# Reordering the head ends and the expert-weight splits of an attention and mixture-of-experts layer

## The edit

Three things. At a head's end the four reciprocals are issued first, and the four broadcasts with their follow-up work after them. In the expert stage, the loads, casts and subtractions of the next expert's weights stand in program order right behind the accumulation of the current expert's first token tile (they stood behind its last), and across the border of the two groups too; the waits for a PSUM tile name the accumulation that freed it. The residual add of the second LayerNorm moves from VectorE to GpSimd. Matmuls, loads and stores keep their number and sizes.

```diff
                                   linv[64:65, qt * 512:qt * 512 + 512],
                                   av_ps[qt][64:65, :]))(),
                               waits=[(s2av, p.cur(s2av))], inc=s2li)
-                        wt_b = [(s2li, p.cur(s2li))]
+                    li_base = p.cur(s2li)
+                    for qt in range(4):
+                        wt_b = [(s2li, li_base - 3 + qt)]
                         p.add("tensor",
...
-                    ew_marks = []
+                    order = [(g, e) for g in range(2) for e in range(E)]
+                    marks = {}
+                    smarks = {}
+                    slot_free = {0: 0, 1: 0, 2: 0}
+
+                    def sched_loads(eli):
+                        e_i = order[eli][1]
+                        for ci in range(8):
+                            n = st.setdefault("n4", 0)
+                            st["n4"] = n + 1
+                            if eli > 0 or ci >= 2:
+                                wt = [(s4wl, p.cur(s4wl) - 1)]
+                            else:
+                                wt = [(s4wl, gwt_done), (s4gt, 8)]
+                            p.dma("gpsimd",
+                                  (lambda e_i=e_i, ci=ci, n=n:
+                                   lambda e: e.dma_start(
+                                       wst4[n % 2][:, :],
+                                       ew_d[e_i, ci * 128:(ci + 1) * 128,
+                                            :]))(),
+                                  waits=wt, inc=s4w[n % 2])
+                            wt_h = [(s4w[n % 2], p.cur(s4w[n % 2]))]
+                            if ci == 0 and eli >= 2:
+                                wt_h.append((s4t, marks[eli - 2]))
+                            p.add("scalar",
+                                  (lambda eli=eli, ci=ci, n=n:
+                                   lambda e: e.copy(
+                                       ew_h[eli % 2][:, ci * D:(ci + 1) * D],
+                                       wst4[n % 2][:, :]))(),
+                                  waits=wt_h, inc=s4wh)
+                            p.add("vector",
+                                  (lambda eli=eli, ci=ci, n=n:
+                                   lambda e: e.tensor_sub(
+                                       ew_l[eli % 2][:, ci * D:(ci + 1) * D],
+                                       wst4[n % 2][:, :],
+                                       ew_h[eli % 2][:, ci * D:(ci + 1) * D]
+                                   ))(),
+                                  waits=[(s4wh, p.cur(s4wh))], inc=s4wl)
+                        smarks[eli] = p.cur(s4wl)
...
-                            wt = [(s4wl, gT_done)]
-                            if p.cur(s4c) >= 2:
-                                wt.append((s4c, p.cur(s4c) - 2))
+                            wt = [(s4wl, gT_done),
+                                  (s4c, slot_free[tc % 3])]
                             if grp > 0:
-                                wt.append((s4s2, p.cur(s4s2)))
+                                wt.append((s4s2, 8 * grp))
                             p.add("tensor", mk_bias(), waits=wt, inc=s4t)
...
                         for e_i in range(E):
-                            eli = len(ew_marks)
-                            for ci in range(8):
...
-                            split_mark = p.cur(s4wl)
-
-                            for tc in tcs:
+                            eli = grp * E + e_i
+                            if eli == 0:
+                                sched_loads(0)
+                            split_mark = smarks[eli]
+
+                            for (ti, tc) in enumerate(tcs):
...
                                       waits=[(s4wl, split_mark),
-                                             (s4c, p.cur(s4c) - 2)],
+                                             (s4c, slot_free[pb])],
                                       inc=s4t)
...
+                                slot_free[pb] = p.cur(s4c)
+                                if ti == 0:
+                                    marks[eli] = None
+                                    if eli + 1 < len(order):
+                                        sched_loads(eli + 1)
+                            marks[eli] = p.cur(s4t)
...
-                            p.add("vector",
+                            p.add("gpsimd",
                                   (lambda tc=tc, pb=pb, sl=sl:
                                    lambda e: e.tensor_add(
                                        s2b[pb][:, :],
...
```

More of the change, by code:

```diff
@@ L1134, in build @@
                     gT_done = p.cur(s4wl)
-                    ew_marks = []
+                    order = [(g, e) for g in range(2) for e in range(E)]
[36 more added lines that the diff above has]
+                        smarks[eli] = p.cur(s4wl)
+                    ln2_done = {}
                     for grp in range(2):
@@ L1171, in build @@
                                   waits=[(s4t, p.cur(s4t))], inc=s4c)
+                            slot_free[tc % 3] = p.cur(s4c)
                         for e_i in range(E):
-                            eli = len(ew_marks)
-                            for ci in range(8):
[L1176 to L1199, removed]
-                                p.add("vector",
[L1201 to L1208, removed]
@@ L1209, in build, with mk_exp @@
-                            split_mark = p.cur(s4wl)
-                            for tc in tcs:
+                            eli = grp * E + e_i
[3 more added lines that the diff above has]
+                            for (ti, tc) in enumerate(tcs):
                                 pb = tc % 3
                                 sl = tc % 8
-                                def mk_exp(e_i=e_i, tc=tc, pb=pb, eli=eli):
+                                def mk_exp(eli=eli, tc=tc, pb=pb):
@@ L1247, in build @@
                                       waits=[(s4wl, split_mark),
-                                             (s4c, p.cur(s4c) - 2)],
+                                             (s4c, slot_free[pb])],
                                       inc=s4t)
                                 p.add("vector",
-                                      (lambda e_i=e_i, tc=tc, pb=pb, sl=sl:
+                                      (lambda eli=eli, tc=tc, pb=pb, sl=sl,
+                                              e_i=e_i:
                                        lambda e: e.scalar_tensor_tensor(
@@ L1259, in build @@
                                       waits=[(s4t, p.cur(s4t))], inc=s4c)
-                            ew_marks.append(p.cur(s4t))
+                                slot_free[pb] = p.cur(s4c)
[4 more added lines that the diff above has]
+                            marks[eli] = p.cur(s4t)
                         experts_done = p.cur(s4c)
@@ L1332, in build @@
                                   waits=[(s4o, p.cur(s4o))], inc=s4od[pb])
+                        ln2_done[grp] = p.cur(s4s2)
                     final_od = (p.cur(s4od[0]), p.cur(s4od[1]))
```

## The program it belongs to

```python
q = (x @ Wq + bq).reshape(B, S, H, Dh); k = ...; v = ...; r = (x @ Wr + br).reshape(B, S, H, Dr)
q = concatenate([q, r], -1); k = concatenate([k, r], -1)      # B, S, H = 4, 4096, 16; Dh + Dr = 64 + 32
attn = softmax(einsum('bqhd,bkhd->bhqk', q * scale, k))
out = einsum('bhqk,bkhd->bqhd', attn, v).reshape(B, S, 1024) @ Wo + bo
x = layernorm(x + out)
logits = einsum('bsd,ed->bse', x, gate_w) + gate_b            # 8 experts, the best 2 are kept
gate_score = softmax(where(top2, logits, -inf))
expert_out = einsum('bsd,edo->bseo', x, expert_w) + expert_b  # expert_w: 8 x 1024 x 1024
x = layernorm(x + einsum('bseo,bse->bso', expert_out, gate_score))
```

## Baseline

| what | value |
|---|---|
| time, median of 5 runs (lowest to highest) | 8362.73 us (7636.65 to 8476.39) |
| the profiled execution's own time | 7629.5 us |
| its span on the slowest core | 7627.9 us |
| TensorE matmul busy | 5811.0 us, 76% |
| VectorE busy | 3115.2 us, 41% |
| ScalarE busy | 1648.6 us, 22% |
| GpSimd busy | 324.1 us, 4% |
| moved by DMA | 259.81 MB, mean 34 GB/s |
| longest lines of the chain that ended last | expert matmuls L1236 18%, weight loads 3% |

### One profiled run, no edit

One profiled execution on the slowest core, in us unless ns is written; L12 is line 12 of the kernel. 1 busy time (PEld: TensorE's weight loads), 2 busy tenths in 40 slices (PEclk: granted clock), 3 DMA queues, 4 the chain that ended last, 5 costly groups with the idle time before them and its releaser, 6 DMA issues. The chain is left out here.

```text
span 7627.9 us, 71621 instructions; the slowest of 8 cores (7598.9 to 7627.9 us)
## 1 busy us (share of the span) xinstructions
PE 5811.0 (76%) x25512; PEld 2584.0 (34%) x25512; DVE 3115.2 (41%) x3500; ACT 1648.6 (22%) x2639; POOL 324.1 (4%) x572
## 2 busy tenths in 40 slices
PE   4789887938888888889988888876557787487774
PEld 2333333414333333334433333332223333133332
DVE  2111212215666666666666666663331111311112
ACT  2222222213333333333332323221100000100000
POOL 1111111200000000000000000000000000000000
PEclk9889888869888888889988888888768898698887
DMA  3332332210000000000000000001101101201111
GB/s 89 51 56 50 55 54 67 65 29 27 19 19 19 19 19 16 11 16 16 17 19 19 19 19 19 1 20 50 50 23 44 40 27 45 66 27 40 44 33 47
DMA packets 70757, 259.81 MB, mean 34 GB/s; under 512 B 11266, under 2 KB 11394, under 8 KB 67282
## 3 DMA queue, kind: packets, MB, share of 16 engines
q0 software_dynamic: 43392, 140.81, 7.5%
q1 hardware_dynamic: 27026, 114.43, 4.9%
HBM read 183.24 MB, written 71.96 MB: 33 GB/s over the span
## 5 line engine op out<-in xcount | busy, mean ns | idle before, releaser
L647 PE MATMUL scp<-q,k 97*128 97x512 bf16 x6144 | 1449.0, 387 | 138.2 <-DMA v<-vscr 137.7
L664 ACT ACTIVATE p<-scp 128x1024 f32<-128x1024 f32 x1024 | 1048.5, 1024 | 2289.5 <-PE scp L647 2283.2
L622 PE MATMUL avp<-p2h,v 128*65 128x512 bf16 x4096 | 1327.0, 386 | 80.2 <-DVE p2l L677 80.2
L677 DVE TENSOR_TENSOR p2l<-p,p2h 128x2048 bf16<-128x2048 f32 x512 | 1173.8, 2293 | 53.4
L1236 PE MATMUL epp<-ewh,at_h 128*128 128x512 bf16 x2048 | 792.3, 387 | 433.8 <-DVE ewl L1202 433.8
L673 DVE CAST p2h<-p 128x2048 bf16<-128x2048 f32 x512 | 628.2, 1227 | 961.4 <-ACT p L664 961.4
L647 PEld LDWEIGHTS scp<-q,k 97*128 97x128 bf16 x6144 | 607.7, 99 | 912.6 <-issue 220.6
L622 PE MATMUL avp<-p2l,v 128*65 128x512 bf16 x2048 | 792.5, 387 | 0.0
L1236 PE MATMUL epp<-ewl,at_h 128*128 128x512 bf16 x2048 | 791.4, 386 | 0.0
L1236 PE MATMUL epp<-ewh,at_l 128*128 128x512 bf16 x2048 | 790.3, 386 | 0.0
L622 PEld LDWEIGHTS avp<-p2h,v 128*65 128x65 bf16 x4096 | 460.9, 113 | 650.8 <-issue 282.2
(11 more groups left out here) (162 smaller groups left out, 4332.2 us busy)
## 6 DMA issues: line engine op xcount, KB each, us to landing
wst<-ew POOLq DMA_DIRECT2D x128, 512.0 KB, 4.2
k<-kscr SPq DMA_DIRECT2D x16, 1552.0 KB
v<-vscr SPq DMA_DIRECT2D x16, 1040.0 KB
xt<-x_kv SPq DMA_DIRECT2D x32, 512.0 KB, 8.1
kscr<-ev POOLq DMA_DIRECT2D x128, 128.0 KB, 2.6
q<-qscr SPq DMA_DIRECT2D x16, 776.0 KB
vscr<-vst_h POOLq DMA_DIRECT2D x8, 1040.0 KB, 14.7
vscr<-vst_l POOLq DMA_DIRECT2D x8, 1040.0 KB, 26.7
```

The source lines that it names most:

```text
L622: last = e.matmul(av_ps[qt][0:65, :], v2[pb][:, va * VL + kc * 65: va * VL + kc * 65 + 65], b[:, qt * 512:qt * 512 + 512], start=(kc == 0 ...
L647: last = e.matmul(sps[:, qi * 512:qi * 512 + 512], k2[pb][0:97, ka * S + kc * 128: ka * S + kc * 128 + 128], q2[pb][0:97, qa * SQ + qt * 5 ...
L664: lambda e: e.activation(p32[pp][:, half * 1024: half * 1024 + 1024], sps[:, :], AF.Exp, scale=SCALE))(),
L677: (lambda pp=pp: lambda e: e.tensor_sub(p_l[pp][:, :], p32[pp][:, :], p_h[pp][:, :]))(),
```

## On the chip

Change in run time: -7.4%.

| | before | after |
|---|---|---|
| median of the runs counted (lowest to highest) | 8193.66 us (7636.65 to 8577.42), 10 runs | 7067.32 us (7055.72 to 7123.18), 6 runs |
| the undisturbed runs among them | 7636.65, 7642.03 and 7645.30 us | all six |
| ratio, undisturbed runs | 1 | 0.9264, 95% interval 0.9215 to 0.9313 |
| span of the profiled execution, slowest core | 7627.9 us | 7121.5 us (cores 2 to 5 at a lower clock in the projections) |

In some executions of either kernel a pair of cores or more is granted a lower clock for part of the time (0.81 where the others show 1.00), and the run is longer by it, as seven of the ten runs before and seven of eight further runs after were (7360.96 to 8074.38 us, the eighth 7043.79), so the two medians do not compare, the ratio is one of undisturbed runs, and the stage times are read from cores that were not touched.

A forecast was written before the change was run, and what follows sets the result against it. The prediction took TensorE's standstills at head ends and in the expert stage as what the change acts on: 7638 - 190 - 440 + 24, about 7030 us, made 7040 by small stalls; range 6930 to 7210 us, eight times in ten.

The forecast's parts named there:

- main cause: Expert stage: next expert's splits behind the first tile's accumulation remove 15 of 16 TensorE waits, 15 x 29.5, about 440 us.
- the head ends: Attention, 16 head ends: reciprocals first let broadcasts and next scores run beside VectorE, about 12 us each, 190 us in all.
- three more tiles: Expert stage: three PSUM tiles keep TensorE running during VectorE's stall, about 10 us a tile, 30 us against 27.
- 10 us in reserve: Expert stage: small stalls, as 27 us and a semaphore against 30 us is tight, move about 7030 to 7040 us.
- expert term: Expert stage: 15 waits of 27.1 us vanish, each with some 2.4 us of half-clock restart, about 440 us.
- The add on GpSimd: Final normalization: moving the residual add frees nothing, loads stay behind stores; 1.5 us more, 16 times, 24 us lost.
- The way to no gain: Expert stage: unbroken matmuls get less clock, 0.69 would give back 590 us, about 7630 us; chance within 2%: 0.02.

## Looking back

### Why the prediction held in the main, and the step that failed

The forecast was 7040 us, 6930 to 7210, counted from 7638 us, about what the undisturbed runs before took (7636.65 to 7645.30), and not from the median of 8362.73 us shown before; the median came out at 7067 us, and the ratio of undisturbed runs at 0.9264. The direction, the main cause and the range held. One term was clearly mis-sized, the head ends.

**Main cause: the splits of the next expert's weights stood behind the last accumulation in VectorE's order, and TensorE waited for them; now they stand behind the first.** The forecast put 440 us on it: 15 waits of 27.1 us and 2.4 us of slow restart each. Of 421 to 434 us of such waits, 26 to 27 are left. With nothing but the splits put back to the end of an expert, the kernel took 0.9805 of the time before, lowest 7483.76 us, and its expert stage 1862 to 1884 us, where the kernel before had 1864 to 1881; with the splits early it takes 1447 us. That stage gained 425 us net, with some 10 us lost inside it to the slower add at the border of the groups, so the splits gave about 435 us.

**Why it could be hidden.** The forecast said that three PSUM tiles let TensorE run three more tiles, 30 us, while VectorE is held up for 27, and it kept 10 us in reserve for small stalls. The splits hold VectorE for 24.5 us, the three tiles take 31.1 (3 x 10.36), the PSUM tile that TensorE needs next is free some 4 us early, and no stall appears; the 10 us of reserve were not needed. With two PSUM tiles and all else the same, TensorE waited 110.3 us for accumulations and the expert stage was 143 us longer. So a third of the expert stage's gain hung on a buffer that the diff does not touch.

**The step that failed: "about 12 us a head ... about 190 us in all" for the head ends; measured, 164 us.** The forecast added up the waits that VectorE would lose, 2.61 + 3 x 2.25 us for the broadcasts and 2.77 us for the next scores, and they are gone: the next head's first cast comes 12.6 us earlier. But it took the earlier scores as pure gain. With the scores done early TensorE stands idle for 8.8 us until VectorE has finished the old head and split the new one's first block, its clock falls to the lower level, and the next head's first value product takes 5.0 us where it took 2.6. From the third cast on the gain is 10.2 us a head. Attention gained 154 us and the stretch behind the last head 10, together 164; with the old head end put back alone, attention was 3349 to 3353 us again. With the gap filled by repeated score matmuls the value product took 2.6 us and attention became another 39 us shorter. The restarts, some 36 us over 15 heads, are more than the 26 us missing from this term; the rest of it came out some 10 us better than forecast. The forecast had used this very cost, 2.4 us for a restart, in its expert term, and did not ask whether the head end would make a new one.

The other terms missed by little and in both directions: 5 us less from the splits, 5 us less lost to the add, 10 us of reserve not used. So the stages add up to 7058 us; that the median is 9 us above that was not traced to a stage.

**The add on GpSimd.** Forecast: 24 us lost in 16 adds, as the loads stay serial behind the stores; the 1.5 us more for one add was an estimate for which no row stood. Measured: 2336 ns against 1225, 1.1 us each, some 10 us at the border (a wait of 95 to 98 us, where it was 86 to 88) and 9 us in the tail. That the tiles stay serial shows in GpSimd's waits before these adds, 151.7 us for the loads of h1. So the move hid nothing, as forecast, and cost about 19 us; no run put the add back alone.

**The way to no gain.** The forecast feared that an unbroken stage is granted less clock, and its 0.69 was the clock at which nothing would be left of the gain; no dense stretch in the rows shows a clock as low. With the new expert stage behind the old head end all eight cores ran it at 1.00, apart from its start and the border of the groups. So the stage does not bring a lower clock by itself. In the profiled execution after, four of eight cores were at 0.81 towards its end, which made it 55 us longer on two of them and 12 to 15 us on the other two; the section on the hardware has the rows.

### What to carry to other kernels

Where one engine both prepares the next operands and frees the buffers of the current ones, the place of the preparation in its queue decides. Put it behind the first release, and count whether the free buffers (tiles x time of one) cover the whole preparation with its loads. When work on the engine that sets the pace is moved earlier, look at the gap it leaves behind: here the row after a gap of 8.8 us ran at half the clock on TensorE, and that belongs into the sum.

### What the runs showed of the hardware

The granted clock also took a value between the two levels, in stretches that could be tied to no operation of the kernel. The profiled execution after, core 0, dense matmuls on both sides of 6677 us:

```profile
core 0: us, PE busy (x) PEld busy (x) DVE busy (x) ACT busy (x) POOL busy (x), PEclk, DMA share, GB/s
6600.00:6640.00 40.00, 39.79 (x183) 18.13 (x186) 12.76 (x11) 8.26 (x8) 3.71 (x7) 1.00 0.28 89
6720.00:6760.00 40.00, 39.73 (x151) 16.55 (x153) 7.69 (x7) 2.09 (x2) 1.59 (x3) 0.81 0.15 49
```

Core 2 at the same time:

```profile
6600.00:6640.00 40.00, 40.00 (x187) 18.16 (x186) 11.36 (x10) 8.26 (x8) 3.69 (x7) 1.00 0.27 80
6720.00:6760.00 40.00, 40.00 (x187) 18.12 (x186) 8.12 (x8) 1.04 (x1) 1.05 (x2) 1.00 0.09 27
```

Core 0 does 151 matmuls where it did 183, until the stage ends; its expert stage takes 1502 us instead of 1447. It came in pairs: cores 0 and 1 here, 6 and 7 some 200 us later, and 2 to 5 early in the projections. It also came with the splits put back to the end of an expert, with a gap in the stage for nearly every expert (cores 4 and 5, an expert stage of 2001 to 2008 us where the other six had 1862 to 1884), so gaps do not keep it away. What brings it on stays open.

The Trainium skill, "TensorE: Matmul & The Clock Gate", Part 1, names a peak-current limit of 13/16 of the clock (0.81) for a whole die once three of its cores run dense matmuls. The value agrees; the condition does not, as this window of the changed kernel with the old head end put back shows, core 0; the seven other cores were as busy (497.6 to 500 of the 500 us) and also at 1.00:

```profile
core 0: us, PE busy (x) PEld busy (x) DVE busy (x) ACT busy (x) POOL busy (x), PEclk, DMA share, GB/s
6500.00:7000.00 500.00, 500.00 (x2319) 226.69 (x2317) 118.27 (x96) 49.56 (x48) 24.27 (x46) 1.00 0.16 49
```

The add on GpSimd (the row of L1291 above) took 1.91 times what it took on VectorE (2336 to 1225 ns). The Trainium skill, "GPSIMD Engine Reference", section 3.1, gives 1.96 for a two-input fp32 add of twice this length; the trace agrees.
